# Moving work off VectorE ahead of attention: ScalarE norm, GpSimd low parts, score tiles first

## The diff under test

- The low parts of the small weights (`ws_l`: wq, wk, wv, wo, router) are all made by GpSimd at the end of the state-space block. Before, VectorE made those of wq and wk (`wql`) and GpSimd the others (`wl`), both in the second block.
- The second batch entry's first norm: VectorE only takes the moments; GpSimd works out `-mean * rstd`, ScalarE applies scale and bias, GpSimd adds the position table. Before, VectorE centred it and did scale and positions in one pass.
- TensorE's order: the score tiles s0.0, s1.0, s2.0 come ahead of the second entry's transposes xT0.1 and xT1.1; some score tiles have other PSUM places. VectorE takes s0.0 ahead of v0.0.
- GpSimd's list of large-weight pieces and its waits (`rest`) is reordered.

```diff
 PE_STEPS
-    warm8 xT0.0:3 xT1.0:0 warm4 q0.0:3 k0.0:1 q1.0:2 k1.0:3 v0.0:0 xT0.1:3 xT1.1:1 s0.0:2 s1.0:0 warm3 s2.0:2 warm1
-    s3.0:0 warm1 s4.0:2 q0.1:3 s5.0:1 v0.1:0 s6.0:2 mT0.0:3 s7.0:1 k0.1:0 s8.0:2 q1.1:3 s9.0:1 k1.1:2 st0.0:0
-    s10.0:1 warm2 ...
+    warm8 xT0.0:3 xT1.0:0 warm4 q0.0:3 k0.0:1 q1.0:2 k1.0:3 v0.0:0 s0.0:2 s1.0:1 warm2 s2.0:0 xT0.1:3
+    s3.0:2 xT1.1:1 warm1 s4.0:0 q0.1:3 s5.0:2 v0.1:1 s6.0:0 mT0.0:3 s7.0:2 k0.1:1 s8.0:0 q1.1:3 s9.0:2 k1.1:1 st0.0:0
+    s10.0:2 warm2 ...
 ACT_STEPS
-    zero0.0 zero1.0 xT0.0 xT1.0 q0.0 k0.0 q1.0 k1.0 up_high0.0 zero0.1 up_high1.0 xT0.1 up_high2.0 zero1.1
+    zero0.0 zero1.0 xT0.0 xT1.0 q0.0 k0.0 q1.0 k1.0 norm0.1 up_high0.0 zero0.1 up_high1.0 xT0.1 up_high2.0 zero1.1
     up_high3.0 xT1.1 up_high4.0 exp0.0 q0.1 ...
 DVE_STEPS
-    ln10.0 pos0.0 wql0.0 xT0.0 xT1.0 ln10.1 q0.0 k0.0 pos0.1 q1.0 k1.0 v0.0 xT0.1 s0.0 s1.0 s2.0 xT1.1 s3.0 s4.0 s5.0 q0.1
+    ln10.0 pos0.0 xT0.0 xT1.0 ln10.1 q0.0 k0.0 pos0.1 q1.0 k1.0 s0.0 v0.0 s1.0 s2.0 xT0.1 s3.0 xT1.1 s4.0 s5.0 q0.1
 POOL_STEPS
-    one0.0 ln10.0 one1.0 wl0.0 ln10.1 one0.1 one1.1 bo0.0 hb0.0 w9.0 w10.0 rest0.0 bo0.1 hb0.1 rest1.0 w11.0 w12.0
+    one0.0 ln10.0 one1.0 ln10.1 one0.1 pos0.1 one1.1 bo0.0 rest0.0 hb0.0 rest1.0 bo0.1
 end of the state-space block, GpSimd
+                    pool.wait_ge(hi_small, 1)
+                    low_part(pool, ws_flat, 0, 2 * WMAT).then_inc(qk_split, 1)
+                    low_part(pool, ws_flat, 2 * WMAT, 3 * WMAT).then_inc(small_split, 1)
+                    low_part(pool, ws_flat, 3 * WMAT, WSMALL).then_inc(small_split, 1)
 second block, ScalarE
+                    elif what == "norm":
+                        act.wait_ge(shift_done, 2)
+                        for i in range(NT):
+                            ins = act.activation(xn[b][:, i, :], tokens(b, i), ACT.Identity, scale=rstd[:, i:i + 1],
+                                                 bias=shift[:, i:i + 1])
+                        ins.then_inc(scaled, 1)
 second block, VectorE
-                    for i in range(NT):
+                    for i in range(0 if b else NT):
                         ins = dve.tensor_scalar(xn[b][:, i, :], tokens(b, i), mv[:, i, 0:1], None, ALU.subtract)
 ...
-                        encode(b)
-                        if b:
+                        if not b:
+                            encode(b)
+                        else:
                             dve.memset(pr[:, :, :], -1.0)
 ...
-                    elif what == "wql":
-                        low_part(dve, ws_flat, 0, 2 * WMAT).then_inc(qk_split, 1)
 second block, GpSimd
+                        if b:
+                            pool.wait_ge(rstd_done[0], b + 1)
+                            pool.tensor_tensor(shift[:, :], mv[:, :, 0], rstd[:, :], ALU.mult).then_inc(shift_done, 1)
+                            pool.wait_ge(shift_done, 1)
+                            pool.tensor_scalar(shift[:, :], shift[:, :], -1.0, None, ALU.mult).then_inc(shift_done, 1)
 ...
-                    elif what == "wl":
+                    elif what == "pos":
+                        pool.wait_ge(scaled, 1)
                         pool.wait_ge(x_ready, 1)
-                        low_part(pool, ws_flat, 2 * WMAT, 3 * WMAT).then_inc(small_split, 1)
-                        low_part(pool, ws_flat, 3 * WMAT, WSMALL).then_inc(small_split, 1)
+                        pool.tensor_tensor(xn[b][:, :, :], xn[b][:, :, :], pe_tab[:, :, :], ALU.add).then_inc(x_ready, 1)
```

More of the change, by code:

```diff
@@ L82 @@
 PE_STEPS = spelled("""
-    warm8 xT0.0:3 xT1.0:0 warm4 q0.0:3 k0.0:1 q1.0:2 k1.0:3 v0.0:0 xT0.1:3 xT1.1:1 s0.0:2 s1.0:0 warm3 s2.0:2 warm1
-    s3.0:0 warm1 s4.0:2 q0.1:3 s5.0:1 v0.1:0 s6.0:2 mT0.0:3 s7.0:1 k0.1:0 s8.0:2 q1.1:3 s9.0:1 k1.1:2 st0.0:0
-    s10.0:1 warm2 s11.0:0 st1.0:1 s12.0:2 st2.0:1 s13.0:0 av0.0 s14.0:2 st3.0:1 mT1.0:3 s15.0:0 st4.0:1 s16.0:2
+    warm8 xT0.0:3 xT1.0:0 warm4 q0.0:3 k0.0:1 q1.0:2 k1.0:3 v0.0:0 s0.0:2 s1.0:1 warm2 s2.0:0 xT0.1:3
+    s3.0:2 xT1.1:1 warm1 s4.0:0 q0.1:3 s5.0:2 v0.1:1 s6.0:0 mT0.0:3 s7.0:2 k0.1:1 s8.0:0 q1.1:3 s9.0:2 k1.1:1 st0.0:0
+    s10.0:2 warm2 s11.0:0 st1.0:1 s12.0:2 st2.0:1 s13.0:0 av0.0 s14.0:2 st3.0:1 mT1.0:3 s15.0:0 st4.0:1 s16.0:2
     av1.0 s17.0:0 st5.0:1 s18.0:2 av2.0 s19.0:1 st6.0:0 s20.0:2 mT2.0:3 st7.0:1 s21.0:0 o0.0:3 s22.0:2 st8.0:1 av3.0
@@ L128 @@
 POOL_STEPS = spelled("""
-    one0.0 ln10.0 one1.0 wl0.0 ln10.1 one0.1 one1.1 bo0.0 hb0.0 w9.0 w10.0 rest0.0 bo0.1 hb0.1 rest1.0 w11.0 w12.0
-    w13.0 rest2.0 w14.0 w15.0 w16.0 rest3.0 w17.0 w0.0 w1.0 rest0.1 w2.0 w3.0 w4.0 rest1.1 w5.0 w6.0 w7.0 rest2.1
+    one0.0 ln10.0 one1.0 ln10.1 one0.1 pos0.1 one1.1 bo0.0 rest0.0 hb0.0 rest1.0 bo0.1
+    w9.0 rest2.0 hb0.1 w10.0 w11.0 rest3.0 w12.0 w13.0 w14.0 rest0.1 w15.0 w16.0 w17.0 rest1.1 w0.0 w1.0 w2.0 rest2.1
+    w3.0 w4.0 w5.0 rest3.1 w6.0 w7.0
     w8.0 ln_mean0.0 ln_stats0.0 lo0.0 lo1.0 lo2.0 lo3.0 ln_mean0.1 lo4.0 lo5.0 lo6.0 ln_stats0.1 lo7.0 lo8.0 lo9.0
@@ L225, in fusion_kernel @@
         hi_small, small_scaled, qk_split = sem("hi_small"), sem("small_scaled"), sem("qk_split")
+        small_split = sem("small_split")
         k_full, root_done, scal_ready = (sem(n) for n in ("k_full", "root_done", "scal_ready"))
@@ L643, in fusion_kernel @@
         eps_ln, eps_attn = sb("eps_ln", [P, NT]), sb("eps_attn", [P, NT])
-        veps, rstd = sb("veps", [P, NT]), sb("rstd", [P, NT])
+        veps, rstd, shift = sb("veps", [P, NT]), sb("rstd", [P, NT]), sb("shift", [P, NT])
         m_neg = [sb(f"m_neg{b}", [P, PARTS, NT, 2, PART]) for b in range(BATCH)]
@@ L662, in fusion_kernel @@
         centred, h2_normal = sem("centred"), sem("h2_normal")
+        shift_done, scaled = sem("shift_done"), sem("scaled")
         q_zero, k_one = sem("q_zero"), sem("k_one")
@@ L672, in fusion_kernel @@
             "up_full", "gelu_done", "mul_done", "hi_done", "lo_done", "down_done"))
-        vinit, lmax_done, small_split, large_high, large_split, out_ready = (
-            sem(n) for n in ("vinit", "lmax_done", "small_split", "large_high", "large_split", "out_ready"))
+        vinit, lmax_done, large_high, large_split, out_ready = (
+            sem(n) for n in ("vinit", "lmax_done", "large_high", "large_split", "out_ready"))
         ROUTE = 6
@@ L881, in first_norm @@
                     moments(lambda i: tokens(b, i), 0, b + 1)
-                    for i in range(NT):
+                    for i in range(0 if b else NT):
                         ins = dve.tensor_scalar(xn[b][:, i, :], tokens(b, i), mv[:, i, 0:1], None, ALU.subtract)
-                    ins.then_inc(centred, 1)
+                    if not b:
+                        ins.then_inc(centred, 1)
                 def encode(b):
```

## The program it belongs to

```python
h = concat([ssm_kernel(log_dt, A, B, C=x), txt], axis=1)     # 16 x 384 x 256
xn = layernorm(h)                                            # (h - mean) / sqrt(var + eps)
xp = xn + pos_encoding                                       # sin/cos table, same for every batch entry
Q, K, V = xp @ Wq.T + bq, xp @ Wk.T + bk, xp @ Wv.T + bv     # 16 heads of 16
out = softmax(Q K^T / scale) V
h = h + norm(xp + out @ Wo.T + bo) * gamma + beta
h = h + experts(layernorm(h))                                # 2 shared + 16 routed, top 4
```

## The kernel as it stood

| | before |
|---|---|
| median of 3 runs | 250.74 us (249.82 to 263.75) |
| profiled execution | 249.59 us |
| its span, slowest core of the page | 247.3 us (cores 243.7 to 247.6) |
| TensorE matmul busy | 178.6 us (72%) |
| VectorE busy | 167.4 us (68%) |
| ScalarE busy | 131.2 us (53%) |
| GpSimd busy | 111.1 us (45%) |

### One profiled run, no edit

How to read it: one execution, slowest core, us unless ns; L and a number is a source line. 1 busy time by engine, 2 the same in 40 slices (tenths; PEclk the granted TensorE clock), 3 DMA queues, 4 the chain that set the end, 5 groups by cost and what they waited for, 6 DMA issues and landing times.

```text
span 247.3 us, 4610 instructions; the slowest of 8 cores (243.7 to 247.6 us)
## 1 busy us (share of the span) xinstructions
PE 178.6 (72%) x1689; PEld 137.2 (55%) x1689; DVE 167.4 (68%) x427; ACT 131.2 (53%) x197; POOL 111.1 (45%) x132
## 2 busy tenths in 40 slices
PE   0000000435799998988999989896999999999993
PEld 0000000434595753433334534795998999999993
DVE  3999999996898899999986673418773622222221
ACT  5201989002549646665779597623447644444440
POOL 6000599910999426666620110026453464444441
PEclk9999999965799999999999999997999999999999
DMA  3999500000036072000000000044232051432101
GB/s 84 312 324 323 159 0 0 3 3 3 5 121 260 3 281 106 2 5 2 6 1 0 5 0 1 7 115 140 66 117 76 0 168 29 153 101 68 63 0 64
DMA packets 8181, 19.65 MB, mean 79 GB/s; under 512 B 1152, under 2 KB 4960, under 8 KB 7776
## 3 DMA queue, kind: packets, MB, share of 16 engines
q1 hardware_dynamic: 7648, 18.81, 23.4%
q10 hardware_dynamic: 512, 0.56, 0.6%
HBM read 13.72 MB, written 0.84 MB: 59 GB/s over the span
## 4 chain that ended last, share of the span: by engine, by line
PE 53%; DVE 9%; ACT 4%; DMA 4%; POOL 2%; issue 2%; ACTq 0%; DVEq 0%
PE ring L1166 9%; PE ring L1110 7%; PE ring L1111 7%; PE ring L1112 7%; PE av_ps L1183 5%; ACT probs L827 4%; PE side L1110 3%; PE side L1111 3%; PE side L1112 3%; DVE m_neg L988 3%; DMA gates<-gate_dram 2%; PE av_ps L1111 2%; PE av_ps L1112 2%; PE av_ps L1110 2%; DMA gate_dram<-gate_t 1%
## 5 line engine op out<-in xcount | busy, mean ns | idle before, releaser
L1057 POOL TENSOR_TENSOR act_l<-gated,act_h 128x384 fp32r<-128x384 f32 x36 | 36.9, 1028 | 55.2 <-ACT act_h L780 55.1
L876 DVE TENSOR_TENSOR gated<-gated,gates 128x384 f32<-128x384 f32 x32 | 19.0, 597 | 41.4 <-ACT gated L769 35.7
L988 DVE TENSOR_REDUCE m_neg<-ring 128x2 f32<-128x768 f32 x48 | 44.2, 951 | 3.5 <-PE ring L1166 2.4
L827 ACT ACTIVATE probs<-ring 128x768 f32<-128x768 f32 x48 | 37.9, 810 | 14.7 <-PE ring L1166 10.8
L614 PE MATMUL kps<-GR,ZR 128*32 128x32 f32 x256 | 7.3, 240 | 49.3 <-DVE GI L411 49.3
L1166 PE MATMUL ring<-QK 64*128 64x384 f32 x192 | 33.9, 408 | 4.3 <-ACT probs L827 2.8
L614 PEld LDWEIGHTS kps<-GR,ZR 128*32 128x32 f32 x256 | 6.8, 154 | 49.6 <-issue 44.8
L1110 PE MATMUL ring<-dn_h,act_h 128*128 128x256 f32 x108 | 31.0, 287 | 2.4 <-POOL act_l L1057 2.4
L1166 PEld LDWEIGHTS ring<-QK 64*128 64x128 f32 x192 | 16.3, 184 | 28.3 <-issue 12.1
L780 ACT ACTIVATE act_h<-gated 128x384 fp32r<-128x384 f32 x36 | 18.8, 523 | 24.8 <-DVE gated L876 23.6
L1111 PE MATMUL ring<-dn_l,act_h 128*128 128x256 f32 x108 | 30.8, 285 | 0.0
(11 more groups left out here) (238 smaller groups left out, 454.4 us busy)
## 6 DMA issues: line engine op xcount, KB each, us to landing
gates<-gate_dram SPq DMA_DIRECT2D x16, 384.0 KB, 3.6
up_raw<-in_w_up SPq DMA_DIRECT2D x1, 2304.0 KB, 16.6
dn_raw<-in_w_down SPq DMA_DIRECT2D x1, 2304.0 KB, 23.0
QK<-qk_h SPq DMA_DIRECT2D x8, 192.0 KB, 2.4
QK<-qk_h SPq DMA_DIRECT2D x4, 384.0 KB, 2.7
QK<-qk_l SPq DMA_DIRECT2D x8, 192.0 KB, 2.4
ws_raw<-in_w_small SPq DMA_DIRECT2D x1, 1040.0 KB, 10.1
out<-h SPq DMA_DIRECT2D x2, 384.0 KB, 2.5
```

What stands on the lines that cost most here:

```text
L827: read(act.activation(probs[:, r % NP], psum(what, n, b).rearrange("p (e n) -> p e n", e=2)[:, :, 0:TOK], ACT.Exp), what, n, b, 2)
L876: dve.tensor_tensor(gated[:, u % 3, :], gated[:, u % 3, :], gates[at % GATE_RING][:, q % 2, :], ALU.mult) \
L988: read(dve.tensor_reduce(m_neg[b][:, n // NT // PART, n % NT, :, n // NT % PART], psum(what, n, b).rearrange("p (e n) -> p e n", e=2)[:, : ...
L1057: pool.tensor_tensor(act_l[:, u % 3, :], gated[:, u % 3, :], act_h[:, u % 3, :].bitcast(f32), ALU.subtract).then_inc(lo_done, 1)
```

## On the chip

Run time went up by 3.3%.

The changed kernel took 258.19 us (median of 4 runs, 257.81 to 258.4) against 250.28 us before. The ratio is 1.033, with a 95% interval of 1.030 to 1.036, so it is slower by about 8 us. The forecast was 253.2 us. Medians here are over all runs, while ratios and intervals leave out slow runs, in which the cores of one half of the chip show a lower clock whatever the kernel, as in one run of the kernel before (263.75 us).

The account below looks back on a forecast made before the run. The prediction took TensorE and VectorE as nearly full from 75 to 134 us, so that stretch's start counts. A lag of +3.0 us, less perhaps 0.5 us regained, led to a forecast of 253.2 us, range 250.2 to 255.6 us.

Parts of the forecast that it names:

- Nothing gained at the front: Start of the 75 to 134 us stretch: less VectorE work gains nothing; first score tile still waits for DMA at 75.84 us.
- q0.1 late by 3.0 us: TensorE's q0.1, behind late copies of xT0.1 and xT1.1: comes at about 83.4 us instead of 80.43 us.
- The sum is +3.0 us: Whole kernel: all later work hangs on q0.1, so its 3.0 us carry through, less perhaps 0.5 us.
- 0.5 us to be regained: Work behind q0.1: perhaps 0.5 us of the lag comes back from small waits on VectorE's side.

## Looking back

### Why the prediction was wrong

The main cause of the outcome: the new order of TensorE's steps leaves gaps in its work between 75 and 84 us, and in them or just behind them the granted clock fell from 2.4 to 1.2 GHz on all eight cores. With those gaps filled by 24 matmuls that compute nothing, and every wait ahead of q0.1 left in place, the changed kernel took 252.9 us instead of 258.2 us. So filling the gaps was worth 5 of the 8 us. Between the first score tile and the router's maximum, on the mean of eight cores, the changed kernel is 7.9 us longer than the one before and 3.7 us longer than the one with the gaps filled: 3.7 us are the clock, 4.3 us the later work. The rest of the 5 us comes from a wait for GpSimd behind the maximum, which differs from core to core in every kernel. The new order put alone into the kernel before took 256.9 us against 249.5 us.

- **Nothing gained at the front: right.** The prediction held that VectorE's 1.22 us for the low parts lay off the path. Moved alone, they left the time at 249.8 against 250.0 us. The first score tile started at 76.5 us in the changed kernel against 75.9 us before, on the mean of eight cores, which the forecast had at the same time; the cores of one kernel differ by more.
- **q0.1 late by 3.0 us: right.** It named the path: v0.0's place frees late, s2.0 waits for it, xT0.1 and then xT1.1 come late because ScalarE's 1.5 us of zeros stand between their copies. Measured on one core: xT0.1's copy at 79.6 us (forecast 79.3), xT1.1's at 82.4 us (82.2), q0.1 at 83.8 us (83.4), 3.3 us later than before. With the clock kept up, the whole kernel was 3.4 us slower, where the forecast had 2.5 us (3.0 less 0.5). That these are so close is in part luck: by the router's maximum the later work had cost 4.3 us, and the lag shrank only behind it, in a wait for GpSimd that the forecast didn't look at.
- **"The sum is +3.0 us": this step failed.** It took every duration from rows at full clock and added only the lag, so it left out what the waits do to TensorE's clock. The kernel before had a page that showed full clock in this stretch, and also five keep-warm matmuls in exactly these waits. The change kept three of the five and lengthened the gaps: 0.59, 1.28 and 1.67 us on one core, where before none was over 0.25 us. The first two sufficed on most cores: with two of ScalarE's steps moved so that the third shrank to 0.33 us on this core, the clock still fell on seven of eight. The clock was at 0.50 from about 80 to 89 us, and a 128x384 matmul took 0.52 instead of 0.34 us. That took the lag from 3.3 us at q0.1 to 6.0 us at the first exponential; with the gaps filled it stayed at 3.4 us between the two.
- **A new wait in the score loop: missed.** k1.1 and st1.0 now use the same PSUM place, so st1.0 waits for VectorE's read of k1.1. The first two exponentials are 2.23 us apart instead of 1.70 us; with the old places put back they are 1.70 us apart again. That is 0.5 us. In the changed kernel TensorE has gaps of 0.38 and 0.79 us there, the clock fell a second time, at 100 us, and the lag went to 7.9 us by the fourth exponential; with all gaps filled it was 4.2 us there. With ScalarE's zeros moved, the same two gaps stood there and the second fall came on one core of eight, so the gaps alone don't explain it. The forecast had allowed 0.5 us to be regained in this stretch; none was.
- **The norm over ScalarE and GpSimd: rightly without a term here, but not free.** In the new order its delay is hidden. With the old order of TensorE and VectorE put back into the changed kernel it is not: TensorE waited 1.9 us for GpSimd's addition, the clock fell on four of eight cores, and the kernel took 254.2 us against 249.5 us.

The Trainium skill, "TensorE: Matmul & The Clock Gate", section "What's actually happening", says that the throttled clock is the default and that activity releases it; the falls seen here, only after stretches with gaps, agree. Its section "A second HAM failure mode: psum-queue depth-cycling" describes, for a bf16 kernel that cycles through PSUM banks, an engine that "micro-idles between MM groups frequently enough that HAM oscillates" (HAM is its name for what watches the activity). The trace agrees: on the core of the rows above, no single gap ahead of the first fall was over 1.28 us.

### What to carry to other kernels

A wait moved onto TensorE has two prices, the wait itself and the half-speed work after it; here they were of one size (4.3 us for the later work and 3.7 us for the clock up to the router's maximum, and filling the gaps gave back 5 of 8 us at the end). Where the kernel before has keep-warm matmuls, they mark waits that sit near the edge: when an order is changed around them, list TensorE's new gaps and refill them before judging the order. And when a buffer place changes hands, check who must have read it out before the next user, first for the step that moved and then for each step behind it.

### What the runs showed of the hardware

- The clock fell without one long idle stretch. In the changed kernel on core 5 TensorE was busy 1.29 of 2 us from 76 us and 1.35 of 2 us from 78 us, with gaps of 0.59 and 1.28 us, and was at half clock by 80 us. In the kernel before without its five keep-warm matmuls, the clock on the same core fell just before 80 us, after gaps of 1.16 and 0.43 us and as one of 0.42 us began. On core 2 of the changed kernel it fell last of all: it was still 1.00 through a gap of 2.70 us that ended at 83.39 us, and fell between 84 and 85 us, with TensorE busy 1.00 of 1 us.
- The same program and the same wait gave different clocks on different cores. With the old order put back into the changed kernel, a wait of 1.91 to 1.94 us stood on all eight cores; the clock fell on four. These cores reached the router's maximum some 3 us later than the others, so the time of the slowest core goes by the unluckiest one.
- The clock stayed down while TensorE was fully busy: on core 5 of the changed kernel it was busy 2.00 of 2 us in each stretch from 84 us and had full clock again only during the stretch from 88 us.
